# Moving VectorE's copy of the transposed norm tile behind the logit rows of its step

## The chip, the cores and the metric

The kernel runs on one core of a Trainium2 chip. The metric is the device time of one execution in microseconds (us); lower is better. The engines are TensorE (PE in the profile; PEld is its weight load), VectorE (DVE), ScalarE (ACT) and GpSimd (POOL); SyncE (SP) issues the DMAs. Each engine runs its own instructions in the order in which they are written, and waits on semaphores for the others.

## The reference

A pre-layernorm graph attention layer over 32 batches, with 256 nodes, 512 features and 16 heads of 32:

```python
h = jnp.maximum(_layernorm(x, axis=-1), 0.0)
q, k, v = (split_heads(h @ W.T) for W in (Wq, Wk, Wv))
bias = (adj + adj)[:, None]
a = jnp.einsum('bhnd,bhmd->bhnm', q, k) * scale + bias
row_nonzero = jnp.any(a != 0, axis=-1, keepdims=True)
a = jnp.where(row_nonzero, a, -jnp.inf)
p = jax.nn.softmax(a, axis=-1)
p = jnp.where(jnp.isnan(p), 0.0, p)
o = jnp.einsum('bhnm,bhmd->bhnd', p, v)
x = x + o.transpose(0, 2, 1, 3).reshape(B, N, D) @ Wo.T
```

## The kernel before

Everything of size is computed in pairs of float16 numbers (`_hi` and `_lo`), three products for one. The kernel is a software pipeline written out by hand. A *slot* belongs to one current batch and has 16 *steps*, s = 0 to 15. In one slot the kernel treats the current batch's attention, the previous batch's output and the next batch's projections at once. `t.prev`, `t.cur` and `t.nxt` say which of the three exist; the first slot has only a next batch, the last only a previous one. Each engine has its own `slot(t)` function that lists what it does at each step, and that list is the order on the engine. There are 34 slots, of which 30 lie in the steady loop. In the steady loop a group of four heads (c = 0 to 3, also called head group) takes four steps, and the same stage of the next group comes four steps later.

The path of one head group through the engines, with the names and lines that matter here:

- TensorE computes the scores of a group (`scores`, L971) at steps 0, 4, 8, 12. It computes one half of a projection at each step (`project`, L953): j = 0, 1 are Q at steps 0 to 3, j = 2, 3 are K at steps 4 to 7, j = 4, 5 are the previous batch's output projection at steps 8 to 11, j = 6, 7 are V at steps 12 to 15. A step of `slot` on TensorE runs, in this order, the norm turn, the turn of the layernormed input, the value products, the projection and the scores.
- VectorE turns the scores into logits and row minima in 8 units of 256 columns for each group, `logit_rows` (L669), three at step 1, three at step 2, two at step 3 of the four steps. ScalarE computes the exponentials with row sums (`exp_rows`, L488) and rounds them to float16 (`round_probs`, L501). GpSimd computes the lower half (`split_probs`, L394). SyncE transposes both halves by DMA (`pt<-p`).
- At steps 3, 7, 11, 15 VectorE computes the reciprocal of the row sums and the flags of rows that are not all zero (`invert`, L686 `recip` and L687 `some`). One step later GpSimd multiplies both out into `norm` (`spread_norm`, L403). At steps 1, 5, 9, 13 TensorE turns that tile into PSUM (`turn_norm`, L999, "norm turn" below).
- At steps 2, 6, 10, 14 VectorE copies the turned tile from PSUM into `norm_t` (`take_norm`, L706) and increments `norm_taken`. TensorE's value products of the group at steps 3, 7, 11, 15 (`values`, L1025) wait for this semaphore, and for the transposed probabilities. They write the same PSUM bank from which the copy reads, and the norm turn of the next group waits for `o_ready`.
- One step after the products VectorE multiplies them by `norm_t` (`take_o`, L698), and a step later GpSimd splits the result into `o_hi` and `o_lo` (L413, L416).

Which copy belongs to which group in a steady slot: step 2 is group 3 of the previous batch, steps 6, 10 and 14 are groups 0, 1 and 2 of the current one.

Around it VectorE also has the residuals (`residual`, L759) at steps 10 and 12. They wait for the two halves of the output projection, TensorE's steps 8 and 9 for the first and steps 10 and 11 for the second. ScalarE drains the projections out of PSUM: V at steps 14 and 0 (`take_v`, L528, "V drain"), Q at steps 2 and 4 (`take_q`, L511), K at steps 6 and 8 (`take_k`, L518). The V drain of step 14 waits for V's first half, which TensorE finishes at step 13. GpSimd's list has at step 3 the layernorm of the batch after the next (L368, L374) and at step 4 the norm tile of group 0.

At step 10 VectorE's order before is: the copy, the first residual, three logit units. Where there is no residual it is: the copy, three logit units.

Of the kernel before, what the change touches and what calls it, by code (L numbers as in the profile page):

```python
# [16 lines left out]
NC = D // P  # L17
# [51 lines left out]
def emit(nc, x_d, adj_d, wq_d, wk_d, wv_d, wo_d, out_d):  # L69
# [5 lines left out]
    with ctx:  # L75
# [115 lines left out]
        def need(eng, s, value):  # L191

            if isinstance(value, int) and value <= 0:
                return
            eng.wait_ge(s, value)
# [61 lines left out]
        def group(t, c):  # L257

            d = c // NC
            return (d, c % NC) if t.has(d) else (None, None)  # L260

        def later(t, d):

            return t.nxt and t.batch(d) < NB
# [296 lines left out]
        def _(dve):  # L561
# [9 lines left out]
            def ln_statistics(t, d, u):  # L571
                if u == 0:
                    dve.wait_ge(x_in[t.batch(d) % X_RING], 16 * (t.batch(d) // X_RING + 1))
                v.bn_stats(stats[:, u, :], xs[:, t.batch(d) % X_RING, u, :]).then_inc(stat_step, 1)

            def ln_mean_var(t, d):
                step = 2 * NU * t.batch(d)
                for u in range(NU):
                    dve.wait_ge(stat_step, step + (u + 1))
                    v.bn_aggr(mean_var[:, u, :], stats[:, u, :]).then_inc(stat_step, 1)  # L580
                dve.wait_ge(stat_step, step + 2 * NU)
                v.tensor_scalar(neg_mean[:], mean_var[:, :, 0], -1.0, None, ALU.mult).then_inc(ln_stats, 1)
                v.tensor_scalar(var_s[:], mean_var[:, :, 1], EPS, 2.0 ** (-2 * H_UP), ALU.add, ALU.mult)\
                 .then_inc(ln_stats, 1)
# [70 lines left out]
            def logit_rows(t, c, first_unit, last_unit):  # L655
                d, c = group(t, c)
                if d is None:
                    return

                b = t.batch(d)  # L660
                if first_unit == 0:
                    dve.wait_ge(scores_ready, NC * b + (c + 1))
                    if c == 0:
                        dve.wait_ge(adj_scaled, b + 1)
                for n in range(first_unit, last_unit):
                    h, u = HC * c + n // NU, n % NU

                    need(dve, probs_ready, H * b + (h - 3))
                    v.tensor_tensor_reduce(out=logits[:, h % 4, u, :],  # L669
                                           in0=ps[:, S_BANK + h % HC, N * u:N * u + N],  # L670
                                           in1=adj_s[:, t.par(d), u, :], scale=sigma[:, 0:1], scalar=3e38,
                                           op0=ALU.add, op1=ALU.min,
                                           accum_out=row_min[:, t.par(d), u, h:h + 1]).then_inc(logits_ready, 1)

            def invert(t, d, c):


                if c == 0:

                    dve.wait_ge(rows_tested, 2 * (t.batch(d) + 1))  # L680

                dve.wait_ge(probs_ready, H * t.batch(d) + HC * (c + 1))

                need(dve, norm_ready, NC * t.batch(d) + c)
                hs = slice(HC * c, HC * c + HC)
                v.reciprocal(recip[:], row_sum[:, t.par(d), :, hs]).then_inc(norm_step, 1)  # L686
                v.scalar_tensor_tensor(out=some[:], in0=row_min[:, t.par(d), :, hs], scalar=0.0,  # L687
                                       in1=some_qk[:, t.par(d), :, hs], op0=ALU.not_equal, op1=ALU.max)\
                 .then_inc(norm_step, 1)
# [11 lines left out]
            def take_norm(t, d, c):  # L701

                dve.wait_ge(norm_turned, NC * t.batch(d) + (c + 1))

                need(dve, o_ready, NC * t.batch(d) + c)
                v.tensor_copy(norm_t[:], ps[:, PV_BANK, N:2 * N]).then_inc(norm_taken, 1)  # L706
# [11 lines left out]
            def take_v(t, d, u):  # L718

                dve.wait_ge(v_hi_ready, (2 if Y_C else 1) * (NU * t.batch(d) + u + 1))  # L720
                v.scalar_tensor_tensor(out=v_lo[:, t.par(d), u, :], in0=ps[:, PJ_BANK + u, :], scalar=DOWN,
                                       in1=v_hi[:, t.par(d), u, :], op0=ALU.mult, op1=ALU.subtract)\
                 .then_inc(pj_taken[u], 1)

            def take_qk(t, j):


                dve.wait_ge(pj_hi, 4 * t.batch(1) + (j + 1))
                g = j % 2
                hi, lo = (q_hi, q_lo) if j < 2 else (k_hi, k_lo)  # L730
                v.scalar_tensor_tensor(out=lo[:, t.par(1), 2 * g:2 * g + 2, :].rearrange("p c n -> p (c n)"),  # L731
                                       in0=ps[:, PJ_BANK + g, :], scalar=-DOWN if j < 2 else DOWN,
                                       in1=hi[:, t.par(1), 2 * g:2 * g + 2, :].rearrange("p c n -> p (c n)"),
                                       op0=ALU.mult, op1=ALU.subtract).then_inc(pj_taken[g], taken_step(t, j))
# [21 lines left out]
            def residual(t, u):  # L756

                dve.wait_ge(pj_full, pj_full_at(t, 4 + u))
                v.scalar_tensor_tensor(out=xs[:, t.batch(-1) % X_RING, u, :], in0=ps[:, PJ_BANK + u, :],  # L759
                                       scalar=out_scale[:, 0:1], in1=xs[:, t.batch(-1) % X_RING, u, :],  # L760
                                       op0=ALU.mult, op1=ALU.add).then_inc(pj_taken[u], taken_step(t, 4 + u))
# [2 lines left out]

            def slot(t):
                for s in range(H):
                    if s == 2 and t.prev:
                        take_norm(t, -1, NC - 1)
                    if s % 4 == 2 and s >= 6 and t.cur:
                        take_norm(t, 0, s // 4 - 1)  # L770
                    if t.prev and s in (10, 12):
                        residual(t, (s - 10) // 2)
                    if s == 1 and t.cur:
                        take_v(t, 0, 1)
                    if s == 15 and t.nxt:
                        take_v(t, 1, 0)
                    if s in (3, 5, 7, 9) and t.nxt:
                        take_qk(t, (s - 3) // 2)
                    if s % 4 == 3 and t.cur:
                        invert(t, 0, s // 4)  # L780
                    if s % 4:
                        logit_rows(t, (s + 3) // 4, *LOGITS[s % 4])
                    if later(t, 2):
                        if s == (5 if t.first else 0):
                            for u in range(NU):
                                ln_statistics(t, 2, u)
                        if s == (5 if t.first else 2):
                            ln_mean_var(t, 2)
                        if s in take_h_steps(t):
                            k = take_h_steps(t).index(s)  # L790
                            take_h(t, 2, k, 2 * t.batch(2) + (k + 1))
                    if t.nxt:
                        if s == (10 if t.first else 4):
                            check_adj(t)
                        if s == 14:
                            test_rows(t)
                    if s in (0, 4) and t.prev:
                        take_o(t, -1, NC - 2 + s // 4)
                    if s % 4 == 0 and s >= 8 and t.cur:
                        take_o(t, 0, s // 4 - 2)  # L800
                    if s == 0 and t.prev:
                        take_probs_t(t, -1, NC - 1)
                    if s % 4 == 0 and s >= 4 and t.cur:
                        take_probs_t(t, 0, s // 4 - 1)
                    if t.first:

                        if s in (3, 4):
                            weight_max(s - 1)
                        if s in (6, 10):
                            weight_row_max(2 + s // 10)  # L810
                        if s in (7, 11):
                            weight_scale(2 + s // 11)
                        if s == 8:
                            weight_rest(2)
                    if t is second:

                        if s - 1 in range(WO_STEP, WO_STEP + NC):
                            kc = s - 1 - WO_STEP
                            weight_chunk_rest(3, kc, PJ_BANK + kc % 2)

            run(dve, slot)


# [278 lines left out]
```

## Time and profile before

| what | value |
|---|---|
| time, median of 3 runs | 1051.25 us (1047.35 to 1052.45) |
| time of the profiled execution | 1051.25 us |
| its span | 1049.5 us |
| TensorE busy | 990.6 us (94%) |
| ScalarE busy | 937.7 us (89%) |
| VectorE busy | 903.7 us (86%) |
| GpSimd busy | 888.3 us (85%) |
| mean granted TensorE clock | 0.989 of full speed |

The span is what the trace covers; the time has 1.75 us more around it. Busy time does not count waits on semaphores. In the rows below, L with a number is a line of the kernel, an arrow `out<-in` names what an instruction writes and reads, and a bracket at the end of a row gives how long the engine sat idle ahead of it and which instruction ended that wait. A row without a bracket had no idle time that counts. VectorE's instructions overlap a little, so the distance from start to start is the pace, not the duration.

### The profile page before, as it was taken

Reading aid. Unit: us, or ns where it says so; the run is one execution under the profiler, and the core shown is the slowest. Engines: PE = TensorE matmul, PEld = TensorE weight load, DVE = VectorE, ACT = ScalarE, POOL = GpSimd, SP = SyncE. Lnnn points to the kernel's source line nnn. Section 1 sums busy time; section 2 is a strip of 40 time slices with the busy share of each in tenths; the row PEclk is TensorE's granted clock in tenths of the full one; section 3 lists DMA queues with packets and bytes.
Section 4 is the critical chain, followed back from the end, with each engine's and each line's share of the span. In section 5 each row is a group of like instructions: output and inputs, shape, how many; then the busy total and the mean of one; then the engine's idle time right before and its main releaser. Section 6 shows DMA issues by size and latency. Waiting matters only on the chain.

```text
span 1049.5 us, 34209 instructions
## 1 busy us (share of the span) xinstructions
PE 990.6 (94%) x11596; PEld 654.6 (62%) x11596; DVE 903.7 (86%) x3218; ACT 937.7 (89%) x3025; POOL 888.3 (85%) x1064
## 2 busy tenths in 40 slices
PE   6789999999999999999999999999999999999977
PEld 5566666666666666666666666666666666666633
DVE  6788898888898888998888989888899988898883
ACT  2399999999899999999999999999999999999994
POOL 1179888898888899888899888899988888988896
PEclk9899999999999999999999999999999999999988
DMA  6079999999999999999999999999999999899997
GB/s 240 11 137 172 184 184 176 180 179 166 190 179 184 176 177 170 187 185 184 182 169 183 173 190 183 184 174 176 179 179 187 185 176 180 172 178 164 168 172 145
DMA packets 569582, 182.62 MB, mean 174 GB/s; under 512 B 542784, under 2 KB 550976, under 8 KB 569408
## 3 DMA queue, kind: packets, MB, share of 16 engines
q1 hardware_dynamic: 569408, 180.43, 94.5%
q8 instruction: 93, 1.52, 0.6%
q14 instruction: 81, 0.66, 0.2%
HBM read 29.36 MB, written 16.78 MB: 44 GB/s over the span
## 4 chain that ended last, share of the span: by engine, by line
PE 58%; POOL 21%; DVE 8%; ACT 6%; issue 5%; DMA 1%; POOLq 0%; DVEq 0%; SPq 0%; ACTq 0%
PE ps L953 39%; POOL p L394 10%; PE ps L1025 7%; PE ps L971 5%; POOL xn L374 4%; ACT probs L488 3%; PE ps L999 3%; DVE logits L669 3%; PE ps L836 3%; DVE some L687 2%; ACT p L501 2%; POOL o_lo L416 2%; POOL rstd L368 2%; POOL norm L403 2%; POOL o_hi L413 1%
## 5 line engine op out<-in xcount | busy, mean ns | idle before, releaser
L394 POOL TENSOR_TENSOR p<-probs,p 128x512 f16<-128x512 f32 x512 | 592.2, 1162 | 104.7 <-ACT p L501 101.9
L488 ACT ACTIVATE probs<-logits,row_min 128x256 f32<-128x256 f32 x1024 | 508.9, 503 | 1.2 <-DVE row_min L669 1.2
L669 DVE CUSTOM_DVE_ANT_0 logits<-ps,adj_s,sigma 128x256 f32<-128x256 f32 x1024 | 441.2, 476 | 47.1 <-PE ps L971 47.1
L501 ACT ACTIVATE p<-probs 128x512 f16<-128x512 f32 x512 | 318.8, 623 | 0.0
L953 PE MATMUL ps<-ht_hi,w_hi 128*128 128x256 f16 x1024 | 280.4, 274 | 1.2 <-DVE q_lo L731 1.2
L953 PE MATMUL ps<-ht_hi,w_lo 128*128 128x256 f16 x1024 | 279.7, 273 | 0.0
L953 PE MATMUL ps<-ht_lo,w_hi 128*128 128x256 f16 x1024 | 279.7, 273 | 0.0
L488 ACT ACTIVATION_READ_ACCUMULATOR probs<-logits,row_min 128x1 f32 x1024 | 200.8, 196 | 0.0
L953 PEld LDWEIGHTS ps<-ht_hi,w_hi 128*128 128x128 f16 x1024 | 100.3, 98 | 28.4 <-issue 13.1
L953 PEld LDWEIGHTS ps<-ht_lo,w_hi 128*128 128x128 f16 x1024 | 100.5, 98 | 14.4
L953 PEld LDWEIGHTS ps<-ht_hi,w_lo 128*128 128x128 f16 x1024 | 100.4, 98 | 11.9
L1025 PE MATMUL ps<-pt,v_hi 128*32 128x256 f16 x2048 | 97.6, 278 | 9.5 <-DMA pt<-p 8.1
L953 PE MATMUL ps<-w_hi,ht_hi 128*128 128x512 f16 x256 | 98.0, 383 | 0.1
L953 PE MATMUL ps<-w_lo,ht_hi 128*128 128x512 f16 x256 | 97.7, 382 | 0.0
L953 PE MATMUL ps<-w_hi,ht_lo 128*128 128x512 f16 x256 | 97.5, 381 | 0.0
L416 POOL TENSOR_TENSOR o_lo<-o_norm,o_hi 128x256 f16<-128x256 f32 x128 | 85.8, 671 | 10.7
L953 PE MATMUL ps<-w_hi,o_hi 128*128 128x512 f16 x248 | 94.8, 382 | 0.0
L953 PE MATMUL ps<-w_lo,o_hi 128*128 128x512 f16 x248 | 94.5, 381 | 0.0
L953 PE MATMUL ps<-w_hi,o_lo 128*128 128x512 f16 x248 | 94.5, 381 | 0.0
L731 DVE SCALAR_TENSOR_TENSOR k_lo<-ps,k_hi 128x512 f16<-128x512 f32 x64 | 44.2, 690 | 46.1 <-ACT k_hi L518 46.1
L687 DVE SCALAR_TENSOR_TENSOR some<-row_min,some_qk 128x8 f32<-128x8 f32 x128 | 83.4, 651 | 0.0
L669 DVE DVE_READ_ACCUMULATOR2_ANT row_min<- 128x1 f32 x1024 | 82.1, 80 | 0.0
(84 smaller groups left out, 1676.8 us busy)
## 6 DMA issues: line engine op xcount, KB each, us to landing
xs<-in_x SPq DMA_DIRECT2D x32, 512.0 KB, 4.8
out<-xs SPq DMA_DIRECT2D x64, 256.0 KB, 2.6
adj_raw<-in_adj SPq DMA_DIRECT2D x32, 256.0 KB, 3.3
pt<-p SPq DMA_TRANSPOSE x512, 3.4
w_nat<-in_L_gnn_Wq SPq DMA_DIRECT2D x1, 1024.0 KB, 6.8
w_nat<-in_L_gnn_Wk SPq DMA_DIRECT2D x1, 1024.0 KB, 9.6
w_nat<-in_L_gnn_Wv SPq DMA_DIRECT2D x1, 1024.0 KB, 11.8
w_nat<-in_L_gnn_Wo SPq DMA_DIRECT2D x1, 1024.0 KB, 13.0
```

Of the source, the lines that this page charges most:

```text
L374: g.tensor_scalar(xn[:, u, :], xs[:, t.batch(d) % X_RING, u, :], neg_mean[:, u:u + 1], rstd[:, u:u + 1], ALU.add, ALU.mult).then_inc(xn_re ...
L394: g.tensor_tensor(p16[:, c % 2, k, 1], probs[:, h % 4].rearrange("p u n -> p (u n)"), p16[:, c % 2, k, 0], ALU.subtract).then_inc(p_split, 1)
L416: g.tensor_tensor(o_lo[:, t.par(d), c, :], o_norm[:, c % 2], o_hi[:, t.par(d), c, :], ALU.subtract).then_inc(o_split, 1)
L488: e = a.activation(probs[:, h % 4, u, :], logits[:, h % 4, u, :], ACT.Exp, bias=row_min[:, t.par(d), u, h:h + 1], scale=-1.0, accum_out=ro ...
L501: a.activation(p16[:, c % 2, k, 0], probs[:, h % 4].rearrange("p u n -> p (u n)"), ACT.Copy)\
L669: v.tensor_tensor_reduce(out=logits[:, h % 4, u, :], in0=ps[:, S_BANK + h % HC, N * u:N * u + N], in1=adj_s[:, t.par(d), u, :], scale=sigm ...
L687: v.scalar_tensor_tensor(out=some[:], in0=row_min[:, t.par(d), :, hs], scalar=0.0, in1=some_qk[:, t.par(d), :, hs], op0=ALU.not_equal, op1 ...
L731: v.scalar_tensor_tensor(out=lo[:, t.par(1), 2 * g:2 * g + 2, :].rearrange("p c n -> p (c n)"), in0=ps[:, PJ_BANK + g, :], scalar=-DOWN if ...
L836: m = tr(ps[:, AUX_BANK, N * c + P * u:N * c + P * u + P], xn[:, u, P * (2 * k + c):P * (2 * k + c) + P], ident[:])
L953: m = mm(o, l, r, start=start, stop=stop)
L971: m = mm(ps[:, S_BANK + j, N * u:N * u + N], Q[x][HD * j:HD * j + HD, t.par(d), c, P * u:P * u + P], K[y][HD * j:HD * j + HD, t.par(d), c, ...
L1025: m = mm(o, (v_hi, v_lo)[a][:, t.par(d), mh, HD * h:HD * h + HD], pt16[:, c % 2, j, 2 * NU * b + mh:2 * NU * b + mh + NU + 1:NU, :], start ...
```

## The change

On VectorE the call of `take_norm` moves from the beginning of its step to behind the logit units of the same step. At step 10 it also comes behind the first residual. Nothing else is changed; no instruction, wait or semaphore is added or dropped.

```diff
@@ the vector engine's slot(t)
             def slot(t):
                 for s in range(H):
-                    if s == 2 and t.prev:
-                        take_norm(t, -1, NC - 1)
-                    if s % 4 == 2 and s >= 6 and t.cur:
-                        take_norm(t, 0, s // 4 - 1)
                     if t.prev and s in (10, 12):
                         residual(t, (s - 10) // 2)
...
                     if s % 4:
                         logit_rows(t, (s + 3) // 4, *LOGITS[s % 4])
+                    if s == 2 and t.prev:
+                        take_norm(t, -1, NC - 1)
+                    if s % 4 == 2 and s >= 6 and t.cur:
+                        take_norm(t, 0, s // 4 - 1)
                     if later(t, 2):
```

The function that is moved, and the wait on TensorE's side:

```python
def take_norm(t, d, c):
    dve.wait_ge(norm_turned, NC * t.batch(d) + (c + 1))
    need(dve, o_ready, NC * t.batch(d) + c)
    v.tensor_copy(norm_t[:], ps[:, PV_BANK, N:2 * N]).then_inc(norm_taken, 1)
...
def values(t, d, c):
    ...
    pe.wait_ge(norm_taken, NC * t.batch(d) + (c + 1))
```

## Rows read from the trace of the kernel before

**Rows 1.** The list of waits: engine, line, who released it, us in total, times, longest.

```profile
POOL p L394 <- ACT p L501: 101.9, 161, 15.4
...
PE ps L999 <- POOL norm L403: 23.8, 33, 1.8
...
ACT v_hi L528 <- PE ps L953: 30.8, 32, 5.1
...
DVE xs L759 <- PE ps L953: 13.9, 31, 0.6
...
ACT probs L488 <- DVE row_min L669: 1.2, 2, 1.0
...
PE ps L1025 <- DMA pt<-p: 8.1, 3, 2.7
```

**Rows 2.** Chain that ended last, 499 to 565 us: start, length, what.

```profile
514.52 1.32 PE ps L953 x6
...
559.15 0.44 PE ps L999 x2
```

**Rows 3.** ScalarE's timeline in a steady slot: start, length, line, tiles, [idle before <-releaser].

```profile
514.38 0.60 ACT L528 ACTIVATE v_hi<-ps 128x512 f16<-128x512 f32 x1 [0.83 <-PE ps L953]
...
521.96 0.60 ACT L511 ACTIVATE q_hi<-ps 128x512 f16<-128x512 f32 x1 [0.30 <-PE ps L953]
...
530.43 0.38 ACT L518 ACTIVATE k_hi<-ps 128x256 f16<-128x256 f32 x1 [0.71 <-PE ps L953]
```

**Rows 4.** TensorE's timeline in the same slot: value products (L1025), norm turn (L999).

```profile
508.36 0.42 PE L1025 MATMUL ps<-pt,v_hi 128*32 128x256 f16 x8
...
515.77 0.42 PE L1025 MATMUL ps<-pt,v_hi 128*32 128x256 f16 x8
...
523.16 0.42 PE L1025 MATMUL ps<-pt,v_hi 128*32 128x256 f16 x8
...
528.21 0.44 PE L999 MATMUL ps<-ident,norm 128*128 128x128 f32 x2 [0.69 <-POOL norm L403]
...
531.63 0.42 PE L1025 MATMUL ps<-pt,v_hi 128*32 128x256 f16 x8
```

**Rows 5.** VectorE's timeline around step 10 of the same slot.

```profile
506.30 0.42 DVE L706 COPY norm_t<-ps 128x256 f32<-128x256 f32 x1
507.17 0.75 DVE L759 SCALAR_TENSOR_TENSOR xs<-ps,out_scale,xs 128x512 f32<-128x512 f32 x1 [0.45 <-PE ps L953]
507.84 0.48 DVE L669 CUSTOM_DVE_ANT_0 logits<-ps,adj_s,sigma 128x256 f32<-128x256 f32 x1
...
509.05 0.08 DVE L669 DVE_READ_ACCUMULATOR2_ANT row_min<- 128x1 f32 x1
...
512.73 0.48 DVE L669 CUSTOM_DVE_ANT_0 logits<-ps,adj_s,sigma 128x256 f32<-128x256 f32 x1 [1.00 <-PE ps L971]
```

**Rows 6.** All instructions that write the norm copy's tile: ns min/median/max.

```profile
L706 DVE COPY norm_t<-ps x128: 409/418/424, 61.5 to 1038.6; 128x256 f32<-128x256 f32 x128
```

**Rows 7.** VectorE's timeline, the copies of steps 14, 2 and 6.

```profile
513.95 0.42 DVE L706 COPY norm_t<-ps 128x256 f32<-128x256 f32 x1
...
521.79 0.41 DVE L706 COPY norm_t<-ps 128x256 f32<-128x256 f32 x1
...
528.79 0.42 DVE L706 COPY norm_t<-ps 128x256 f32<-128x256 f32 x1
```

**Rows 8.** All instructions of line 687, the tile `some`: ns min/median/max.

```profile
L687 DVE SCALAR_TENSOR_TENSOR some<-row_min,some_qk x128: 108/658/1101, 56.8 to 1034.7; 128x8 f32<-128x8 f32 x128
```

**Rows 9.** VectorE's timeline in the slot of batch 31, a multiply (L698).

```profile
1033.28 0.41 DVE L698 TENSOR_TENSOR o_norm<-ps,norm_t 128x256 f32<-128x256 f32 x1
```

**Rows 10.** TensorE's timeline in the slot of batch 31, a norm turn.

```profile
1033.83 0.41 PE L999 MATMUL ps<-ident,norm 128*128 128x128 f32 x2 [1.34 <-DVE o_norm L698]
```

**Rows 11.** Stretch: length, busy us of PE, PEld, DVE, ACT, POOL, granted clock, DMA.

```profile
1033.80:1036.20 2.40, 2.37 (x32) 1.33 (x32) 1.03 (x3) 1.16 (x4) 2.32 (x4) 1.00 1.05 248
```

**Rows 12.** Chain that ended last, in the last slots.

```profile
1023.61 2.67 PE ps L953 x6
```

## The prediction

> **What bounds the kernel now.** I looked at the busy shares first (table above): TensorE 94%, ScalarE 89%, VectorE 86%, GpSimd 85%. No engine is full, so the shares decide nothing; the limit is a loop that passes over several engines. The list of waits [rows 1] says who gives way to whom: TensorE waits for GpSimd's norm tile 33 times at 0.72 us (23.8 / 33), ScalarE waits for TensorE's projections once a slot at its V drain (30.8 us, 32 times), GpSimd waits for ScalarE's rounded probabilities (101.9 us, 161 times), and none of TensorE's steady waits is for VectorE. The chain that ended last [rows 2] has the same pieces again 30.94 us later: a norm turn at 528.21 and one at 559.15. The reader is to see the handovers between two of them. TensorE is on the chain from the norm turn of step 5 to the end of step 13, without idle time. That end releases ScalarE's V drain, which had been idle for 0.83 us [rows 3]. ScalarE runs on, is held once more by TensorE at the Q drain (0.30 us), and GpSimd, waiting for its halves, ends with the norm tile for which TensorE has been idle 0.69 us at step 5 [rows 4]. So the loop of one slot is TensorE steps 5 to 13, ScalarE, GpSimd, TensorE. A delay of TensorE between steps 5 and 13 goes into the next slot in full; one between steps 1 and 5 first uses up those 0.69 us.
>
> **The change, part by part.** Nothing is added or removed: 128 copies of 418 ns [rows 6] stay, no DMA is touched and no other engine's order changes. In each step 2, 6, 10 and 14 the copy now stands behind the three logit units, which are 1.21 us of VectorE (507.84 to 509.05, [rows 5]), and at step 10 behind the residual too. What it is moved past gets earlier by 0.34 us at most; what waits for it is TensorE's value product one step later, with all of TensorE's order behind it.
>
> Step 10 (head group 1). Before, the copy ran at 506.30 and was over at 506.72, in time that VectorE would have idled anyway, because the residual waits for TensorE until 507.17 [rows 5]. After the change the residual still starts at 507.17, as TensorE's step 9 releases it. The units start at 507.84 and the copy at 509.05, and it ends at 509.05 + 0.42 = 509.47. TensorE starts the value products at 508.36 today, with no idle time ahead of them [rows 4]. The release itself takes up to 0.14 us (a VectorE multiply ends at 1033.28 + 0.41 = 1033.69, TensorE starts on it at 1033.83, [rows 9, 10]); the lower bound is nothing. So TensorE gets a new wait of 1.11 to 1.25 us. I take 1.2, nearer to the measured release. It is no accident of one slot: the residual has waited 0.45 us in each of 31 slots (13.9 / 31, [rows 1]), and both ends of the race start from the same TensorE matmul, so a longer period doesn't open it. Queued behind the waiting products are TensorE's steps 11, 12 and 13, whose end releases the V drain. That is the part of the loop without slack, so all of the 1.2 us goes into the period. VectorE's 1.00 us of idle time ahead of the scores of step 12 [rows 5] is no cover, since those scores are late too.
>
> Step 14 (group 2). The copy ends at 513.95 + 1.21 + 0.42 = 515.58, released by 515.72; the products start at 515.77 [rows 4, 7]. Both follow from the scores of step 12 and shift together, so a margin of 0.05 us or more remains. Cost 0, between 0 and 0.1 a slot.
>
> Step 2 (group 3). The copy ends at 521.79 + 1.21 + 0.42 = 523.42, released by 523.56, against 523.16 [rows 4, 7]: a wait of 0.26 to 0.40 us. It falls ahead of the norm turn that is idle 0.69 us [rows 4], and 0.3 us of that remains. The Q drain behind it moves by 0.4 us and ScalarE has 0.71 us to spare at the K drain [rows 3]. Cost 0; with this cover gone 0.4 a slot.
>
> Step 6 (group 0). The copy ends at 528.79 + 1.63 = 530.42, or 0.4 later with the late scores of step 4, against 531.63 [rows 4, 7]. Cost 0.
>
> The 0.34 us that the units gain at steps 2, 6 and 14 go to nobody: ScalarE waited for a row minimum twice in the whole run, 1.2 us [rows 1]. Gain 0 to 1; I take 0.
>
> A side effect is the small instruction on `some` at step 11. It lasts 108 to 1101 ns with a median of 658 [rows 8], though its tile has 8 columns, so something stretches it in most slots. I read the long ones as ending with a GpSimd split. At its new place, about 509.5, it may meet one where it now doesn't, and then it ends up to 1.0 us later (1101 - 108 ns). The second residual behind it at step 12 waits for TensorE's step 11, which is 1.2 us late, and the scores behind that leave 1.00 us [rows 5]. That hides it. Cost 0, and 1.0 a slot at most with the cover gone.
> The Trainium skill, "SBUF — State Buffer", section "Who interferes with whom", says that a VectorE instruction with two SBUF inputs and a GpSimd instruction that reads SBUF shut each other out for a whole instruction. `some` has two SBUF inputs, and its spread agrees. The moved copy reads PSUM alone and keeps to 409 to 424 ns [rows 6], as the rule has it, so by the rule the copy's own cost at the new place is also nil and the sum the same, unless the cover of `some` fails (rival E).
>
> The clock. After an idle time of 1.34 us TensorE was granted 1.00, its upper level of 2.4 GHz [rows 10, 11]. After waits of up to 2.7 us for transposes [rows 1] six matmuls took 2.67 us instead of 1.32 [rows 2, 12], which is the lower level of 1.2 GHz. The new wait of 1.2 us is below the first of these. Cost 0.
>
> Sum. The slots of batches 1 to 30: 30 x 1.2 = 36.0 us. In the slot of batch 31 the chain runs over GpSimd's split of the output behind the late products; bounds 0 and 1.2, I take 0.8. In the slot of batch 0 there is no residual, so its 0.67 us (507.17 to 507.84) don't stand ahead of the copy: at most 1.2 - 0.67 = 0.5, of which the wait of the next norm turn can hide all; I take 0.2. In all 37.0 us, or 3.5%, on the profiled execution's own 1051.25 us (span 1049.5), which is also the median of the three runs: **1088 us**.
>
> **The rivals.**
> A, the forecast: the wait of step 11 goes wholly into the period. 1088, its own range 1081 to 1095 (1.0 to 1.4 us a slot, the upper end with the margin of step 14 used up). Chance 0.74.
> B, absorbed in part: TensorE's late steps eat its idle 0.69 us at step 5, because ScalarE and GpSimd are not delayed along with it. Then 1.2 - 0.7 = 0.5 us a slot, 1051 + 15 = 1066. For it: TensorE does wait there each slot. Against it: the V drain is itself released by TensorE. 0.08.
> C, the move does nothing: the products of step 11 wait for their transposes until 509.5 anyway. 1051. Against it: TensorE starts them at 508.36 right behind its own work, so the transposes were in. 0.04.
> D, faster: the logit units set the pace, and 0.34 us at three steps of 30 slots give 31 us, 1020. It decides from the point on where ScalarE waits for row minima, and two waits in 1049 us say that this point is far. 0.03.
> E, the stretched `some` breaks through its cover, by up to 0.7 us a slot: 1088 + 21 = 1109. It decides if it ends more than 1 us later than the second residual's release. 0.05.
> F, the clock: 1.2 us of idle time makes TensorE fall to the lower level, and two such stretches of 1.35 us (2.67 - 1.32) a slot add 2.7 us: 1088 + 81 = 1169. Against it stands the 1.34 us above. 0.06.
>
> **How the numbers follow.** The time is that of A. To leave out no more than two in ten the range takes A whole, B nearly so, and a little above: 1064 to 1098. Half a per cent, or 5 us, is about what a measurement of this kernel can tell from no change. Slower: A, B, E and F, 0.93. Within it: C, 0.04. Faster: D, 0.03.
>
> **What the changed kernel's profile would show.** Norm turns of one group 32.1 us apart instead of 30.94. TensorE idle 1.1 to 1.3 us ahead of the value products of group 1, put down to VectorE's copy, 30 times or more, and 0.3 to 0.4 us ahead of those of group 3, with the wait for the norm tile at step 5 down from 0.69 to about 0.3. The residual's wait at 0.87 instead of 0.45 us. ScalarE idle about 2.0 us ahead of the V drain instead of 0.83, since its work up to there is done as early as now. Granted clock 1.00 in the steady slots. The prediction is wrong if those waits are there and the period grows by less (B) or more (E, F), or if they aren't there at all (C).

## The result and the profile after

| | median | range | runs |
|---|---|---|---|
| before | 1051.38 us | 1047.35 to 1052.45 | 4 |
| after | 1088.22 us | 1087.0 to 1090.36 | 4 |

The ratio is 1.0359, with a 95% interval of 1.0328 to 1.0392: the change makes the kernel 3.6% slower. The profiled execution of the changed kernel took 1090.96 us, with a span of 1089.2 us (before: 1051.25 and 1049.5). The line numbers below are those of each kernel; the moved call shifts none of the lines that matter.

The list of waits of the changed kernel (us in total, times, longest) has the lines that answer to [rows 1]:

```profile
POOL p L394 <- ACT p L501: 142.1, 163, 15.3
...
ACT v_hi L528 <- PE ps L953: 68.6, 31, 5.1
...
PE ps L1025 <- DVE norm_t L706: 49.6, 62, 2.7
...
DVE xs L759 <- PE ps L953: 32.5, 62, 1.6
...
PE ps L999 <- POOL norm L403: 10.3, 30, 1.7
...
PE ps L1025 <- DMA pt<-p: 5.2, 2, 2.7
...
ACT probs L488 <- DVE row_min L669: 1.7, 2, 1.2
```

One of these lines is new: TensorE's value products wait for VectorE's copy, 49.6 us in 62 waits. 32 of them stand ahead of the products of group 1, 1.19 us long in the steady slots, and 30 ahead of those of group 3, 0.33 us long there. TensorE's wait for GpSimd's norm tile has fallen from 23.8 to 10.3 us. ScalarE's wait at its V drain has grown by 37.8 us and GpSimd's wait for ScalarE by 40.2 us: both are late by the same amount as TensorE, and say nothing of a cause of their own.

VectorE's timeline around step 10, to be held against [rows 5]:

```profile
523.14 0.75 DVE L759 SCALAR_TENSOR_TENSOR xs<-ps,out_scale,xs 128x512 f32<-128x512 f32 x1 [0.78 <-PE ps L953]
523.81 0.47 DVE L669 CUSTOM_DVE_ANT_0 logits<-ps,adj_s,sigma 128x256 f32<-128x256 f32 x1
...
525.02 0.42 DVE L706 COPY norm_t<-ps 128x256 f32<-128x256 f32 x1
...
525.46 0.80 DVE L687 SCALAR_TENSOR_TENSOR some<-row_min,some_qk 128x8 f32<-128x8 f32 x1
...
527.88 0.75 DVE L759 SCALAR_TENSOR_TENSOR xs<-ps,out_scale,xs 128x512 f32<-128x512 f32 x1 [0.21 <-PE ps L953]
...
529.96 0.48 DVE L669 CUSTOM_DVE_ANT_0 logits<-ps,adj_s,sigma 128x256 f32<-128x256 f32 x1 [1.00 <-PE ps L971]
```

TensorE's timeline of the same slot, to be held against [rows 4]:

```profile
520.93 0.44 PE L999 MATMUL ps<-ident,norm 128*128 128x128 f32 x2
...
525.58 0.43 PE L1025 MATMUL ps<-pt,v_hi 128*32 128x256 f16 x8 [1.19 <-DVE norm_t L706]
...
533.00 0.42 PE L1025 MATMUL ps<-pt,v_hi 128*32 128x256 f16 x8
...
540.80 0.43 PE L1025 MATMUL ps<-pt,v_hi 128*32 128x256 f16 x8 [0.33 <-DVE norm_t L706]
```
```profile
545.45 0.44 PE L999 MATMUL ps<-ident,norm 128*128 128x128 f32 x2 [0.29 <-POOL norm L403]
...
548.87 0.42 PE L1025 MATMUL ps<-pt,v_hi 128*32 128x256 f16 x8
```

The norm turn of group 1 in the kernel before, which [rows 4] leave out:

```profile
504.96 0.44 PE L999 MATMUL ps<-ident,norm 128*128 128x128 f32 x2
```

The residual starts 2.21 us after the norm turn (523.14 - 520.93), exactly as before (507.17 - 504.96). The copy follows behind the three units at 525.02, ends at 525.44, and TensorE starts 0.14 us later, 4.65 us behind its norm turn. Before, it was 3.40 us (508.36 - 504.96): the products of group 1 are 1.25 us late. Those of group 2 (533.00) have no wait, those of group 3 (540.80) have 0.33 us, and the norm turn of step 5 is left with 0.29 us of idle time instead of 0.69. ScalarE's V drain of step 14:

```profile
531.61 0.60 ACT L528 ACTIVATE v_hi<-ps 128x512 f16<-128x512 f32 x1 [2.09 <-PE ps L953]
```

The chain that ended last shows what a slot now consists of (start, length, what). Before, VectorE was on it only behind step 15:

```profile
516.72 1.02 DVE some L687
```

Now a piece of VectorE also stands in the middle of TensorE's stretch:

```profile
513.24 0.44 PE ps L999 x2
...
521.81 1.31 PE ps L953 x6
...
523.14 0.04 DVE xs L759
...
523.81 0.47 DVE logits L669
...
525.10 0.35 DVE norm_t L706
...
525.58 0.86 PE ps L1025 x24
...
545.45 0.44 PE ps L999 x2
...
577.66 0.44 PE ps L999 x2
```

From norm turn to norm turn it is 32.21 us (577.66 - 545.45) instead of 30.94. Of the 29 such distances from batch 1 to batch 30, 25 lie between 32.19 and 32.21 us.

### The profile page after: what moved, and what is told of

Read it like the earlier page. It is cut to its first block, busy times and chain, and to the rows that moved or that the text cites. A ratio compares the mean times of both kernels' runs of the same rounds, so it can differ in the third digit from the quotient of the medians.

```text
span 1089.2 us, 34209 instructions
## 1 busy us (share of the span) xinstructions
PE 996.3 (91%) x11596; PEld 657.4 (60%) x11596; DVE 921.3 (85%) x3218; ACT 937.2 (86%) x3025; POOL 887.8 (82%) x1064
## 4 chain that ended last, share of the span: by engine, by line
PE 53%; POOL 19%; DVE 14%; issue 7%; ACT 4%; DMA 1%; POOLq 0%; DVEq 0%; SPq 0%; ACTq 0%
PE ps L953 35%; POOL p L394 9%; DVE logits L669 7%; PE ps L1025 7%; PE ps L971 5%; POOL xn L374 4%; PE ps L999 3%; PE ps L836 2%; DVE some L687 2%; ACT probs L488 2%; POOL o_lo L416 2%; POOL rstd L368 2%; ACT p L501 2%; POOL norm L403 2%; DVE norm_t L706 1%
## 5 line engine op out<-in xcount | busy, mean ns | idle before, releaser
L669 DVE CUSTOM_DVE_ANT_0 logits<-ps,adj_s,sigma 128x256 f32<-128x256 f32 x1024 | 434.8, 476 | 60.1 <-PE ps L971 60.1
L1025 PE MATMUL ps<-pt,v_hi 128*32 128x256 f16 x2048 | 97.8, 278 | 57.2 <-DVE norm_t L706 49.6
L1025 PEld LDWEIGHTS ps<-pt,v_hi 128*32 128x32 f16 x2048 | 52.2, 96 | 100.6 <-issue 100.5
L687 DVE SCALAR_TENSOR_TENSOR some<-row_min,some_qk 128x8 f32<-128x8 f32 x128 | 101.4, 792 | 0.0
L528 ACT ACTIVATE v_hi<-ps 128x512 f16<-128x512 f32 x64 | 38.2, 597 | 71.4 <-PE ps L953 68.6
```

Source lines behind the costliest of these rows:

```text
L528: a.activation(v_hi[:, t.par(d), u, :], ps[:, PJ_BANK + u, :], ACT.Copy, scale=DOWN)\
L669: v.tensor_tensor_reduce(out=logits[:, h % 4, u, :], in0=ps[:, S_BANK + h % HC, N * u:N * u + N], in1=adj_s[:, t.par(d), u, :], scale=sigm ...
L1025: m = mm(o, (v_hi, v_lo)[a][:, t.par(d), mh, HD * h:HD * h + HD], pt16[:, c % 2, j, 2 * NU * b + mh:2 * NU * b + mh + NU + 1:NU, :], start ...
```

## The experiments

Twelve kernels, each timed beside the kernel before on the same chip. "Slot" is the distance between the norm turns of group 0 in the undisturbed steady slots.

### Which of the four places

Only step 10 (the second copy call goes behind the units, the others stay):

```diff
                     if s == 2 and t.prev:
                         take_norm(t, -1, NC - 1)
-                    if s % 4 == 2 and s >= 6 and t.cur:
+                    if s in (6, 14) and t.cur:
                         take_norm(t, 0, s // 4 - 1)
...
                         logit_rows(t, (s + 3) // 4, *LOGITS[s % 4])
+                    if s == 10 and t.cur:
+                        take_norm(t, 0, s // 4 - 1)
```

> Only the copy of step 10 (group 1) stands behind the residual and the three logit units; those of steps 2, 6 and 14 stay in their old place. If the wait at step 11 is the whole cause, the slot gets the whole 1.25 us and the time is that of the full change, 1086 to 1090 us; TensorE's 0.33 us wait ahead of the products of group 3 is gone and its wait for the norm tile at step 5 is back at 0.69 us. Rival: the four moved copies share the cost (VectorE as a whole runs later), then a quarter to a half of it, 1060 to 1070 us.

Measured: 1087.82 us (1086.53 to 1091.05), ratio 1.0358 with an interval of 1.0335 to 1.038; slot 32.20 us. All of the loss is here. The 0.33 us ahead of the products of group 3 are gone, and the norm turn of step 5 waits its full 0.69 us again:

```profile
543.47 0.44 PE L1001 MATMUL ps<-ident,norm 128*128 128x128 f32 x2 [0.69 <-POOL norm L403]
```

So TensorE is 1.25 us late at step 11 and still idles as long as ever at step 5: the norm tile for which it waits there has become late by the same amount. That rules out rival B, by which this idle time would have absorbed part of the delay.

Only steps 2, 6 and 14:

```diff
-                    if s == 2 and t.prev:
-                        take_norm(t, -1, NC - 1)
-                    if s % 4 == 2 and s >= 6 and t.cur:
+                    if s == 10 and t.cur:
                         take_norm(t, 0, s // 4 - 1)
...
                         logit_rows(t, (s + 3) // 4, *LOGITS[s % 4])
+                    if s == 2 and t.prev:
+                        take_norm(t, -1, NC - 1)
+                    if s in (6, 14) and t.cur:
+                        take_norm(t, 0, s // 4 - 1)
```

> The counterpart: the copies of steps 2, 6 and 14 stand behind the units, that of step 10 stays ahead of the residual. If the 0.33 us at group 3 are taken out of the 0.69 us wait at step 5, and the margin at step 14 holds, the time is that of the kernel before, 1050 to 1053 us. Rival, no cover: 0.33 us in 31 slots, 1061 us, or more with the other places. Rival, the units gain from standing first: up to 0.34 us at three steps of 30 slots, down to 1020 us.

Measured: 1050.89 us (1047.73 to 1052.91) against 1049.71 of the kernel before, ratio 1.0002 with an interval of 0.999 to 1.0014; slot 30.95 us. TensorE's timeline shows that the wait at group 3 is there all the same, and is paid out of the next one:

```profile
520.64 0.43 PE L1027 MATMUL ps<-pt,v_hi 128*32 128x256 f16 x8 [0.33 <-DVE norm_t L706]
...
525.29 0.44 PE L1001 MATMUL ps<-ident,norm 128*128 128x128 f32 x2 [0.29 <-POOL norm L403]
...
543.78 0.42 PE L1027 MATMUL ps<-pt,v_hi 128*32 128x256 f16 x8
```

The 0.33 us ahead of the products of group 3 and the 0.29 us ahead of the norm turn take the place of the single 0.69 us of [rows 4]. Both expectations of the loop held, and both rivals (shared cost, gain from early units) are out.

### How the loss grows with what stands ahead of the copy

Three kernels put the copy of step 10 behind the residual and none, one or two of the three units:

```diff
+                    if s == 10:
+                        logit_rows(t, 3, 3, 4)
+                        if t.cur:
+                            take_norm(t, 0, 1)
+                        logit_rows(t, 3, 4, 6)
-                    if s % 4:
+                    elif s % 4:
                         logit_rows(t, (s + 3) // 4, *LOGITS[s % 4])
```

(with one unit; with two the split is at 5; with none the copy stands directly behind the residual).

> At step 10 the copy stands behind the residual but ahead of all three units. It then ends at 507.84 + 0.42 = 508.26 on the old trace's clock, and with the 0.14 us of release TensorE gets it at 508.40 instead of 508.36: 0.04 us a slot, 1052 to 1054 us. If the residual's wait for TensorE were what makes the copy late, a large part of the 37 us would show here.

> At step 10 the copy stands behind the residual and one of the three units, so 0.40 us later than in the run before this one: a wait of 0.45 us for TensorE at step 11. If there is no slack in the loop at this place, each hundredth goes into the period: 30 x 0.45 = 13.5 us, 1063 to 1067 us. If the 0.69 us wait at step 5 took a part, it would hide all of these 0.45 us and the time would stay at 1051 us.

> At step 10 of the kernel before the copy stands behind the residual and two of the three logit units. With none of them the slot took 31.01 us, with one 31.40, with three 32.20. If the loop has no slack at this place the points lie on one line with 0.40 us a unit: 31.80 us a slot and 1073 to 1077 us. If some cover comes in between, the point lies below that line.

| ahead of the copy at step 10 | slot | time | ratio (95%) |
|---|---|---|---|
| nothing (before) | 30.94 us | 1049.7 us | |
| residual | 31.01 | 1053.4 | 1.0033 (1.0019 to 1.0047) |
| residual and 1 unit | 31.40 | 1062.82 | 1.0125 (1.0102 to 1.0147) |
| residual and 2 units | 31.80 | 1074.41 | 1.0226 (1.0207 to 1.0245) |
| residual and 3 units | 32.20 | 1087.82 | 1.0358 (1.0335 to 1.038) |

The slots can be read off the chains of three of these kernels, each the norm turns of two slots that follow each other (31.01, 31.40 and 31.80 us apart):

```profile
587.98 0.44 PE ps L1001 x2
...
618.99 0.44 PE ps L1001 x2
```
```profile
626.34 0.44 PE ps L1004 x2
...
657.74 0.44 PE ps L1004 x2
```
```profile
568.57 0.44 PE ps L1004 x2
...
600.37 0.44 PE ps L1004 x2
```

From one unit to three the points lie on a line of 0.40 us a unit, which is what a unit takes on VectorE (523.81 to 525.02 is three of them). There is no bend: none of the delay is hidden, although TensorE has 0.69 us of idle time elsewhere in the slot. The residual alone ahead of the copy costs 0.07 us a slot; what costs are the units, which start late behind it. The time with one unit came out just below what was expected (1062.82 against 1063 to 1067). A kernel with the copy behind the three units but ahead of the residual was not run.

### Is the wait at step 5 a cover, and for how much

Here step 10 is untouched, and the copy of group 3 goes from step 2 to step 3, behind VectorE's drain of Q:

```diff
-                    if s == 2 and t.prev:
-                        take_norm(t, -1, NC - 1)
...
                     if s in (3, 5, 7, 9) and t.nxt:
                         take_qk(t, (s - 3) // 2)
+                    if s == 3 and t.prev:
+                        take_norm(t, -1, NC - 1)
```

> Step 10 as before; only the copy of group 3 is moved, and further than in the change: from step 2 to step 3, behind the units, the mean and variance and the drain of Q. On the old trace's clock it starts at about 524.36, ends at 524.78 and reaches TensorE at 524.92, 1.76 us late. If the 0.69 us wait for the norm tile at step 5 is a cover for this stretch of TensorE, 1.76 - 0.69 = 1.07 us a slot remain: 1081 to 1086 us, with no wait for the norm tile left. Without a cover it would be 1.76 us a slot, 1104 us. If this part of TensorE were off the loop altogether, 1051 us.

Measured: 1074.44 us (1071.86 to 1074.87), ratio 1.0228 (1.0212 to 1.0244), slot 31.82 us, so 0.88 us a slot where 1.07 was expected; the time lies below the expected 1081 to 1086 us. TensorE's timeline, with the norm turn of group 3, its products and the norm turn of step 5:

```profile
529.85 0.41 PE L999 MATMUL ps<-ident,norm 128*128 128x128 f32 x2
...
534.44 0.43 PE L1025 MATMUL ps<-pt,v_hi 128*32 128x256 f16 x8 [1.56 <-DVE norm_t L706]
...
538.72 0.44 PE L999 MATMUL ps<-ident,norm 128*128 128x128 f32 x2
```

The cover is real and finite: the norm turn of step 5 no longer waits at all, and what exceeds it lengthens the slot. The size was off for two reasons that the rows show. The products start 4.59 us behind their norm turn instead of 2.95 (523.16 - 520.21), so 1.64 us late and not 1.76. The units of step 2 moved up when the copy left them, and the copy starts 4.03 us behind its norm turn (533.88 - 529.85) instead of 4.15 (524.36 - 520.21). And 1.64 - 0.88 leaves 0.76 us of cover, a little more than the 0.69 us of idle time.

### A version that is faster than both

If the loop runs over TensorE's wait at step 5, that wait is where to gain. First GpSimd alone was reordered, then TensorE's turn of the layernormed input was moved too:

```diff
@@ GpSimd's slot(t): layernorm behind the norm tile of group 0
                     if s % 4 == 0 and s >= 4 and t.cur:
                         spread_norm(t, 0, s // 4 - 1)
+                    if s == 4 and later(t, 2):
+                        layernorm(t, 2)
                     split_probs(t, s)
-                    if s == 3 and later(t, 2):
-                        layernorm(t, 2)
@@ second kernel only: turn at 6 and, changed alike, ScalarE's drain at 6; VectorE's at 7
-            return (9, 12) if t.first else (5, 9)
+            return (9, 12) if t.first else (6, 9)
...
-            return (9, 12) if t.first else (6, 11)
+            return (9, 12) if t.first else (7, 11)
```

> All copies in their old place. GpSimd computes the norm tile of group 0 ahead of the layernorm, which moves from step 3 to behind it at step 4. The norm turn of step 5 can then go 2.2 us earlier, but the turn of the layernormed input behind it on TensorE waits for that layernorm, now finished 0.6 us later than before: the wait of 0.69 us changes its name. 1050 to 1056 us. If the norm tile alone made the wait, TensorE's 0.69 us are gained in 30 slots: 1031 us.

> As the run before this one, and TensorE turns the layernormed input at step 6 instead of 5, with ScalarE's and VectorE's drains of it one step later. Then neither turn waits, TensorE's 0.69 us a slot are free, and the loop is left to TensorE's own work of 30.2 us a slot: 0.6 to 0.75 us less in 30 slots, 1028 to 1034 us. If the loop of the steady slots were held by ScalarE and GpSimd rather than closed at this wait, the time would stay at 1051 us.

The list that says at which step the turn uses its PSUM bank changes with it and is left out here.

The first: 1048.38 us, ratio 0.9985 (0.9974 to 0.9996), slot 30.87 us; the time lies a little below the expected 1050 to 1056 us. The wait changed its name, as expected; TensorE's timeline has it ahead of the turn of the input (L836):

```profile
524.29 0.44 PE L999 MATMUL ps<-ident,norm 128*128 128x128 f32 x2
525.20 0.66 PE L836 MATMUL ps<-ident,xn 128*128 128x128 f32 x4 [0.47 <-POOL xn L374]
```

The second: 1041.69 us, ratio 0.9918 (0.9901 to 0.9934). Its best slots take 30.28 us, the 0.66 us less that were expected, but only 12 of the 28 steady slots from batch 1 to batch 28 reach that, and the time lies above the expected 1028 to 1034 us. In the others a part is lost again: in 13 of them TensorE waits 0.3 to 1.6 us ahead of the products of group 0. One such place (norm turn, products):

```profile
581.49 0.44 PE L999 MATMUL ps<-ident,norm 128*128 128x128 f32 x2
...
586.56 0.43 PE L1025 MATMUL ps<-pt,v_hi 128*32 128x256 f16 x8 [1.58 <-issue]
```

Here the products start 5.07 us behind the norm turn, against 3.42 us in a good slot. The profile names no releaser ("issue") or VectorE's drain of K, which had ended before, so the transposes of group 0 were suspected, and the load of x that SyncE issues among them at step 2. The same trace bears this out. First SyncE's issue of the load, then the us from issue to landing of the load and of the next two transposes, which are the last of group 0 (issued at 577.72 and 579.37):

```profile
576.75 0.60 SPq L340 DMA_DIRECT2D xs<-in_x  x1
...
xs<-in_x SPq DMA_DIRECT2D x1, 512.0 KB, 5.7
...
pt<-p SPq DMA_TRANSPOSE x1, 6.1
...
pt<-p SPq DMA_TRANSPOSE x1, 6.9
```

The transpose just ahead of the load took 3.7 us. The last one landed at 579.37 + 6.9 = 586.27, and the products started at 586.56. In a good slot the two transposes behind the load (516.34 and 517.98) took 6.0 and 5.1 us and landed by 523.08, in time for the products at 523.52.

Four more kernels, all built on this one, moved or split loads:

```diff
@@ SyncE's slot(t): the load of x at step 5, or at step 9
-                    if s == 2 and later(t, 3):
+                    if s == 5 and later(t, 3):
@@ in one kernel the load of adj too
-                    if s == 0 and later(t, 2):
+                    if s == 8 and later(t, 2):
@@ in another the load of x in two halves (each semaphore count doubled)
-                        sp.dma_start(xs[:, b % X_RING], xv[b]).then_inc(x_in[b % X_RING], 16)
+                        sp.dma_start(xs[:, b % X_RING, u], xv[b][:, u]).then_inc(x_in[b % X_RING], 16)
```

> The kernel of the run with the norm tile first and the turn at step 6, and SyncE issues the 512 KB load of x at step 5 instead of step 2. In 12 of its slots TensorE waited 0.3 to 1.6 us more ahead of the products of group 0, whose transposes are issued at steps 1 to 4, around that load. If the load holds those transposes up, the waits go and all slots take the 30.28 us of the best ones: 1029 to 1034 us. If it is the amount of DMA work as such, the waits stay or turn up ahead of another group and the time stays at 1038 to 1044 us.

> As the run before this one, and the 256 KB load of adj is issued at step 8 instead of step 0. If both loads hold the transposes of group 0 up, this is the faster of the two, 1028 to 1032 us; if only the load of x does, both are alike within 2 us; if it is the amount of DMA work, 1038 to 1044 us.

> The same kernel with the whole load of x at step 9, among the transposes of group 2. If the wait goes with the load, group 0 and 1 are free of waits and group 2 has them; from split to products group 2 has 5.5 us, group 0 6.3 us and group 1 5.3 us, so its waits should be near those of step 5: 1045 to 1050 us. If group 2 has more room than that, 1031 us.

> The kernel with the norm tile first and the turn at step 6, and the 512 KB load of x split into two loads of 256 KB, issued at steps 2 and 9. The whole load delayed the products of group 0 in many slots when it was issued at step 2, and those of group 1 when it was issued at step 5. If a load holds up the transposes issued around it by its own length, half a load holds them up half as long, which the room of these groups covers: nearly all slots at 30.3 us and 1030 to 1035 us. If any extra load at step 9 disturbs group 1 or 2 as well, 1038 us or more.

| loads | time | ratio (95%) | where TensorE's products wait |
|---|---|---|---|
| x at step 2, adj at 0 | 1041.69 us | 0.9918 (0.9901 to 0.9934) | mostly group 0, 13 slots |
| x at step 5, adj at 0 | 1049.52 | 0.9998 (0.9985 to 1.0011) | mostly group 1, most slots |
| x at step 5, adj at 8 | 1049.25 | 0.9991 (0.9978 to 1.0003) | mostly group 1, most slots |
| x at step 9, adj at 0 | 1039.47 | 0.9885 (0.9864 to 0.9906) | mostly groups 2 and 3 |
| half of x at 2, half at 9, adj at 0 | 1034.35 | 0.9841 (0.9821 to 0.9861) | few, groups 0, 1 and 3 |

The lists of waits of these kernels show the totals for transposes (x at step 5, then at step 9, then in halves):

```profile
PE ps L1025 <- DMA pt<-p: 27.8, 25, 3.1
```
```profile
PE ps L1025 <- DMA pt<-p: 18.7, 21, 2.6
```
```profile
PE ps L1027 <- DMA pt<-p: 8.7, 8, 2.7
```

With the load at step 5 not one of the products of group 0 in the steady loop is late any more (3.42 or 3.43 us in each slot) and those of group 1 are, by up to 1.75 us. Most of the waiting goes with the load of 512 KB, and two loads of 256 KB at steps 2 and 9 cost far less than one of 512 KB at either. Two of these four expectations missed: at step 5 the wait was expected to vanish, and it only moved, for a net loss; at step 9 I took it for as bad as step 5 (1045 to 1050 us) and it was 1039.47. The last kernel, 1.6% faster than the one before the change, is the best of the study.

## Why the prediction was right

- **The loop.** Forecast: TensorE steps 5 to 13, ScalarE, GpSimd, TensorE. The runs show what goes in and what comes out: a delay at step 11 costs its full size (0.40 us a unit without a bend, and with only step 10 moved the 0.69 us at step 5 are back in full), one at step 3 costs nothing up to 0.76 us. What lies between was read from rows, not tested, and the V drain is not the last handover in it. ScalarE waits for TensorE once more, for the end of step 1: 0.30 us ahead of the Q drain, in the kernel before [rows 3] and in the changed one alike. From that drain it runs without a pause to the probabilities for which GpSimd waits ahead of the layernorm and the norm tile (both rows from the changed kernel):

```profile
539.19 0.60 ACT L511 ACTIVATE q_hi<-ps 128x512 f16<-128x512 f32 x1 [0.30 <-PE ps L953]
...
541.36 1.16 POOL L394 TENSOR_TENSOR p<-probs,p 128x512 f16<-128x512 f32 x1 [0.50 <-ACT p L501]
```

  By these rows TensorE's stretch without slack reaches from step 5 to the end of step 1, and a delay between steps 13 and 1 would cost its full size too; the forecast does not say so, and no run put a delay there. The chain of the profile takes a third way, over VectorE's `some` behind step 15 (516.72 above). For delays at steps 11 and 3 all of these readings give the same time.
- **Step 10, the term that decides.** Forecast 1.2 us a slot from a bound of 1.11 to 1.25; measured 1.25, the upper bound, because the release of TensorE by VectorE takes 0.14 us here as in [rows 9, 10]. Taking less than the one release time that the trace had was a rounding without reason; over 30 slots it is 1.5 us.
- **Steps 2, 6 and 14.** Forecast nothing, with 0.26 to 0.40 us of wait at group 3 and about 0.3 us left at step 5. Measured 0.33 and 0.29, and no effect on the time. At step 14 the copy's end at 532.81 (532.39 + 0.42) leaves 0.19 us to 533.00; the room of 0.05 us or more was there.
- **What the units gain.** Nothing, as forecast: ScalarE's waits for row minima stayed at two.
- **`some`.** Forecast up to 1.0 us longer at step 11 and hidden. It took 0.80 us at 525.46, where in the kernel before it took 0.12 us in that slot, and VectorE still idled 1.00 us ahead of the scores (529.96), while the second residual had even to wait 0.21 us for TensorE. That the slot with only step 10 moved, where it is stretched too, grew by the copy's delay alone bears this out. That GpSimd's splits are what stretches it was read from the two timelines; no run took a split away. The Trainium skill, "SBUF — State Buffer", section "Who interferes with whom", says that a VectorE instruction with two SBUF inputs, as `some` is, and a GpSimd instruction that reads SBUF lock each other out. The trace agrees: `some` ended at 526.26 and GpSimd's splits at 526.24 (523.85 + 2.39). As forecast, the 0.80 us were hidden.
- **The clock.** A wait of 1.19 us left TensorE at its upper level of 2.4 GHz: the stretch of 525 to 527 us in the after trace was granted 1.00 (first row below). In the slot of batch 31, behind waits of 2.68 and 2.66 us, it was granted 0.50, the lower level of 1.2 GHz (second row). The price put on rival F was never tested.

```profile
525.00:527.00 2.00, 1.42 (x27) 0.92 (x28) 2.00 (x10) 2.00 (x9) 1.93 (x5) 1.00 0.56 110
...
1060.00:1064.00 4.00, 3.02 (x28) 1.60 (x29) 2.19 (x10) 4.00 (x15) 3.92 (x6) 0.50 1.04 164
```

- **Batches 0 and 31.** Forecast 0.2 and 0.8 us. From the last norm turn of group 0 to the end the traces differ by 0.79 us (31.57 - 30.78). The slot of batch 0 grew by 0.75 us (33.18 - 32.43), more than the 0.5 us given as the most. It comes from step 10: with only that copy moved the slot took 33.14 us, with only the other three 32.43. The products of group 1 are 0.60 us late there (3.37 us behind their norm turn against 2.77); the remaining 0.15 us are not explained.
- **The sum.** Forecast 37.0 us, measured 36.8 between the medians. That they agree so closely is partly luck: 1.5 us too little in the steady slots and 0.5 us in batch 0 would make 39, which is nearer to the 39.7 us between the two spans. The rest differs between the two traces in ways that the forecast does not hold: the changed kernel's first norm turn comes 0.80 us earlier, and two of its slots are 1.05 us longer, where the products of group 0 are late, as the trace of before has two such slots too, of 0.57 and 0.94 us. These are the same waits behind the load of x as in the faster kernel: in one of the two slots the last transpose of group 0 took 7.1 us and landed at 614.07, and the products started at 614.33; in an undisturbed slot it took 5.8 us. In the kernel before it took 6.5 us in the slot that is 0.94 us longer, landed at 283.74, and the products started at 284.03.
- **What the profile would show.** The residual's wait was forecast at 0.87 us and is 0.78: the copy takes 0.42 us but VectorE starts the next instruction 0.34 us after it, so only that is freed. The V drain's wait was forecast at 2.0 and is 2.09.

## What to carry to other kernels

In a kernel where several engines hand over in a ring, look for the stretch of each engine without idle time between two handovers: a small instruction that another engine's stretch waits for should not stand behind work that itself starts late because it waits for that same engine. Here a copy of 0.42 us was free in front of the residual, in time in which VectorE waited anyway; it cost 0.07 us a slot behind the residual alone and 1.25 us behind the residual and the three units. The same move was free at the other three places together, where the waiting stretch had room, and idle time counts as cover only between the delay and the next handover.

## What the runs showed of the hardware

I had not expected that a DMA load holds up the transposes issued behind it (6.1 and 6.9 us to landing instead of 3.7), and that two loads of half the size do less harm than one. With one load of 512 KB a slot at step 2, 5 or 9 the products of group 0, of group 1, or of groups 2 and 3 waited, up to 1.75 us; with 256 KB at each of two steps the time fell by 7.3 us (1041.69 to 1034.35). The Trainium skill, "DMA: Bandwidth & Descriptors", section "Queues, rings and completion order", says that SyncE owns one row of rings, one on each of 16 DMA engines, and that each of these engines takes up its descriptors in ring order. That fits transposes that land late behind a load, and waits that move with it; no run here issued the load from another engine to test it.
